# Moving a kernel's stores from ScalarE's queue into SyncE's queue of loads

### What is the reference?

```python
dWd = ((h_lang @ Wdd.T + bdd) * 0.1).reshape(16, 128, 512)
dWu = ((h_lang @ Wdu.T + bdu) * 0.1).reshape(16, 512, 128)
Wd_b = Wd + dWd
Wu_b = Wu + dWu
down = relu(einsum('bld,bnd->bln', x, Wd_b) + bd)     # x: (16, 512, 512)
out = x + einsum('bln,bdn->bld', down, Wu_b) + bu
```

### What does the change do?

All stores are issued by SyncE. Chunk 0's four pieces are put behind the loads of tiles 17, 19, 20 and 22 of the second array; all others follow the last load of weights. Chunk 3 is stored in pieces of 8, 4, 2 and 2 batches. ScalarE issues no stores any more, and its wait for the last slot goes.

```diff
+STORED_BEHIND = {17: 0, 19: 4, 20: 8, 22: 12}
+LAST_STORES = [(0, 8), (8, 4), (12, 2), (14, 2)]
...
         def _(sp):
...
+            def store(c, b, n):
+                sp.wait_ge(out_ready, c * BATCH + b + n)
+                sp.dma_start(out[c, b // GROUP, :, b % GROUP:b % GROUP + n, :],
+                              x_sb[:, c, b:b + n, :]).then_inc(out_stored, 16)
...
             for k in range(10, TILES):
                 load_tile(TILES + k)
+                if k in STORED_BEHIND:
+                    store(0, STORED_BEHIND[k], GROUP // 2)
+            for c in range(1, DCH - 1):
+                for b in range(0, BATCH, GROUP):
+                    store(c, b, GROUP)
+            for b, n in LAST_STORES:
+                store(DCH - 1, b, n)
+            sp.wait_ge(out_stored, 16 * (len(STORED_BEHIND) + (DCH - 2) * BATCH // GROUP + len(LAST_STORES)))
...
         def _(act):
-            def store(c, b, n):
-                act.wait_ge(out_ready, c * BATCH + b + n)
-                act.dma_start(out[c, b // GROUP, :, b % GROUP:b % GROUP + n, :],
-                              x_sb[:, c, b:b + n, :]).then_inc(out_stored, 16)
...
-            for b in range(0, BATCH, GROUP // 2):
-                store(0, b, GROUP // 2)
-
-            act.wait_ge(generated, 2 * TILES - RING)
-            for c in range(1, DCH - 1):
-                for b in range(0, BATCH, GROUP):
-                    store(c, b, GROUP)
-            for b in range(0, BATCH - PAIR, PAIR):
-                store(DCH - 1, b, PAIR)
-            for b in range(BATCH - PAIR, BATCH):
-                store(DCH - 1, b, 1)
-            act.wait_ge(out_stored, 16 * (2 * BATCH // GROUP + (DCH - 2) * BATCH // GROUP + BATCH // PAIR + 1))
```

### What did one profiled run look like?

The page is one execution under the profiler, slowest core; times in us unless marked ns, Lnnn a source line. Parts: engine busy times, 40 slices in busy tenths (PEclk is TensorE's granted clock), DMA queues, the critical chain, the costliest instruction groups (busy, mean ns, idle before and its releaser), DMA issues.

```text
span 247.2 us, 1950 instructions
## 1 busy us (share of the span) xinstructions
PE 199.3 (81%) x768; PEld 56.3 (23%) x768; DVE 128.9 (52%) x194; ACT 11.8 (5%) x17; POOL 0.2 (0%) x4
## 2 busy tenths in 40 slices
PE   0575587656857783889999999999999999999950
PEld 0000011110111110133333333323322222224420
DVE  0165255426442652222244223499898899998860
ACT  0000000000000000061002400400000000000000
POOL 0000000000000000000000000000000000000000
PEclk9999559979995998599999999999999999999995
DMA  6999999999999999999999999999999999999997
GB/s 246 427 423 424 422 422 420 424 423 422 421 424 420 416 426 418 424 424 424 430 414 424 423 423 420 373 404 374 427 423 428 428 424 420 411 440 426 422 410 290
DMA packets 13689, 101.86 MB, mean 412 GB/s; under 512 B 1648, under 2 KB 1648, under 8 KB 2800
## 3 DMA queue, kind: packets, MB, share of 16 engines
q1 hardware_dynamic: 10944, 83.89, 82.0%
q10 hardware_dynamic: 2736, 17.85, 17.2%
HBM read 84.95 MB, written 16.78 MB: 412 GB/s over the span
## 4 chain that ended last, share of the span: by engine, by line
PE 52%; DMA 43%; DVE 1%; issue 0%; SPq 0%
DMA ring<-wdd 34%; PE main_ps L132 18%; PE main_ps L144 18%; PE gen_ps L122 17%; DMA ring<-wdu 9%; DVE x_sb L226 0%; DVE turned L193 0%; DVE neck L200 0%; SPq L93 0%
## 5 line engine op out<-in xcount | busy, mean ns | idle before, releaser
L122 PE MATMUL gen_ps<-ring,small_sb 128*32 128x512 f32 x512 | 79.2, 702 | 37.7 <-DMA ring<-wdd 29.9
L193 DVE STREAM_TRANSPOSE turned<-gen_ps 128x512 f32<-128x512 f32 x64 | 45.8, 716 | 94.6 <-PE gen_ps L122 94.5
L132 PE MATMUL main_ps<-x_sb,neck 128*128 128x512 f32 x128 | 64.9, 637 | 1.5 <-DVE neck L200 1.5
L144 PE MATMUL main_ps<-neck,wu 128*128 128x512 f32 x128 | 60.5, 609 | 0.0
L226 DVE SCALAR_TENSOR_TENSOR x_sb<-main_ps,small_sb,x_sb 128x512 f32<-128x512 f32 x64 | 45.9, 744 | 2.3
L122 PEld LDWEIGHTS gen_ps<-ring,small_sb 128*32 128x32 f32 x512 | 11.1, 115 | 98.4 <-DMA ring<-wdd 64.7
L132 PEld LDWEIGHTS main_ps<-x_sb,neck 128*128 128x128 f32 x128 | 22.6, 194 | 44.7 <-issue 39.5
L144 PEld LDWEIGHTS main_ps<-neck,wu 128*128 128x128 f32 x128 | 22.6, 189 | 38.2 <-issue 21.6
L200 DVE SCALAR_TENSOR_TENSOR wu<-turned,base 128x256 f32<-128x256 f32 x32 | 19.2, 601 | 1.1
L200 DVE SCALAR_TENSOR_TENSOR neck<-turned,base 128x256 f32<-128x256 f32 x32 | 18.9, 590 | 1.1
L242 ACT ACTIVATE neck<-main_ps,small_sb 128x512 f32<-128x512 f32 x16 | 10.5, 689 | 38.7 <-PE main_ps L132 38.7
## 6 DMA issues: line engine op xcount, KB each, us to landing
ring<-wdd SPq DMA_DIRECT2D x32, 1024.0 KB, 10.9
ring<-wdu SPq DMA_DIRECT2D x32, 1024.0 KB, 10.6
x_sb<-x SPq DMA_DIRECT2D x8, 1536.0 KB, 14.2
out<-x_sb ACTq DMA_DIRECT2D x4, 2048.0 KB, 13.4
x_sb<-x SPq DMA_DIRECT2D x4, 1024.0 KB, 15.5
out<-x_sb ACTq DMA_DIRECT2D x4, 1024.0 KB, 10.1
out<-x_sb ACTq DMA_DIRECT2D x7, 512.0 KB, 9.1
wu<-bases ACTq DMA_DIRECT2D x1, 1024.0 KB, 10.0
```

The costliest lines, as they stand in the source:

```text
L122: last = nc.tensor.matmul(gen_ps[g % GEN_BANKS][QUAD * j:QUAD * j + QUAD, :], cond_t, ring[:, g % RING, j * BANK:(j + 1) * BANK], start=Tr ...
L132: mm = nc.tensor.matmul(main_ps[b % ACC_BANKS][:, :], neck[:, b, c * NECK:(c + 1) * NECK], x_sb[:, c, b, :], start=(c == 0), stop=(c == DC ...
L144: nc.tensor.matmul(main_ps[acc_bank_of_up(u)][:, :], wu[:, c % 2, b, :], neck[:, b, :], start=True, stop=True).then_inc(up_done, 1)
L193: nc.vector.transpose(turned[:, g % GEN_BANKS, :], gen_ps[g % GEN_BANKS][:, :])\
```

### How fast was the old version?

| | |
|---|---|
| time, median of 3 runs | 249.1 us (248.95 to 250.18) |
| the profiled execution: time | 248.96 us |
| the profiled execution: span | 247.2 us |
| PE busy | 199.3 us (81%) |
| DVE busy | 128.9 us (52%) |
| moved by DMA | 101.86 MB, mean 412 GB/s |
| SyncE's queue (q1) | 83.89 MB, 82.0% of 16 engines |
| ScalarE's queue (q10) | 17.85 MB, 17.2% of 16 engines |
| loads of weight tiles | 64 of 1,024 KB, 10.9 and 10.6 us to landing (medians for wdd and wdu) |
| chain that ended last | PE 52%, DMA 43% |

### Faster or slower?

New time over old: 1.0052, so slower.

The change made the kernel slower by 0.5%: 251.07 us (median of 22 runs, 249.25 to 252.47) against 249.8 us for the kernel before (median of 22, 248.33 to 251.63), a ratio of 1.0052 with a 95% interval of 1.0031 to 1.0072. That is 1.3 us. The profiled execution took 251.0 us, with a span of 249.2 us, 2.0 us more than the one shown of before. That one, at 248.96 us, was among the quicker of its kernel.

A forecast was written before the change was run, and what follows sets the result against it. The prediction took the transfers to bound the kernel: 249.1 us before, plus 0.4 us for a queue briefly dry in the middle, minus 0.1 us for larger packets, gave 249.4 us, between 247.6 and 251.1 us.

The forecast's parts named there:

- The transfers bound the kernel, and the bytes are the same: Whole kernel: DMA row at 9, most slices about 424 GB/s; the same 101.86 MB take 240.2 of the 247.2 us span.
- The third store waits for the next generation of a tile, and the queue runs dry around 178 us: Middle, 164.8 to 178.7 us: 5.2 MB sent while 5.9 MB can move; brief dry queue unless 0.7 MB in hand; 0.4 us lost.
- Stores behind the last weights rather than beside them leave the same bytes over, so no cost at the end: End: weights may come earlier, bytes left over are the same, 2.2 MB to move from 240 us; the end stays.
- Larger last stores, in larger packets, 0.1 us gained: End: last store 512 KB instead of 256 KB, leaving at the same moment behind the backlog; larger packets gain 0.1 us.
- The dip from 154.5 us on is no matter of stores: Slices at 373, 404 and 374 GB/s, worth 1.8 us; begins ten us ahead of the first store, so not put down to stores.
- The sum: Whole kernel: 249.1 + 0.4 - 0.1 = 249.4 us, no change.
- the strongest way to slower: Around 178 us: nothing in hand at 164.8 us, queue dry for about 2 us, time 251.1 us; slower given 0.27.
- No change within 0.5%: Whole kernel: time within 0.5% of before, chance 0.53, against 0.27 for slower and 0.20 for faster.

### Why the prediction came out a microsecond low

The main cause of the 0.5%: with all stores in SyncE's queue, twice a weight tile and a store are sent one behind the other into that queue while only about 1 MB is pending (issued, with its packets not yet begun: 0.96 MB at 178 us, 1.04 MB at 211 us), and the transfers then move 351 GB/s (180 to 185 us) and 395 and 370 GB/s (210 to 220 us) instead of about 424. That it takes both conditions at these two places is shown from both sides. With all stores in SyncE's queue still, but one store of 1 MB sent earlier at each of the two places, so that about 2 MB was pending, both dips went and the kernel took 248.96 us, 0.999 of before (0.9966 to 1.0014), against 1.0052 (1.0031 to 1.0072) for the change. At the first place that repair also took the store from behind the tile; with a store right behind the tile and 2.06 MB pending, in a kernel with only the first chunk's stores in SyncE's queue, the rate was 423 GB/s. And with the first chunk's stores as late as in the change, but in ScalarE's queue, there was no dip and a ratio of 0.9994 (0.9968 to 1.002), against 1.0057 (1.0023 to 1.0091) with the same stores in SyncE's queue.

- **The transfers bound the kernel, and the bytes are the same: right.** 101.86 MB both times. The last weight tile landed 2.2 us earlier (219.5 against 221.7 us) and the last addition came 0.36 us earlier than before (238.89 against 239.25 us), and the kernel still ended later.
- **The third store waits for the next generation of a tile, and the queue runs dry around 178 us: right in place, wrong in how, and mis-sized.** The step said that 0.7 MB in hand at 164.8 us would keep the queue from running dry. There was 1.24 MB when the tile of 164.2 us was issued, and 0.96 MB was still pending at 178 us: the queue was low, and not dry, when the next tile was issued. The term was 0.4 us; the window of 180 to 185 us moved 351 GB/s where before it moved 424, which is 0.86 us. What the step left out is the queue: it took the lateness for the cost, but the same lateness in ScalarE's queue cost nothing (416 GB/s in that window).
- **Stores behind the last weights rather than beside them leave the same bytes over, so no cost at the end: this step failed.** It asked only whether enough bytes were left at 240 us, and not whether the queue was full at 211 us, where the stores were moved behind the last tile. There the change moved 395 and 370 GB/s in the two windows of 210 to 220 us, a loss of 0.98 us, and with those later stores alone moved to SyncE the kernel was 0.40% slower (ratio 1.004, 1.0007 to 1.0072).
- **Larger last stores, in larger packets, 0.1 us gained: the direction is likely right, the size open.** Alone in ScalarE's queue the larger pieces gave 0.998 (0.9954 to 1.0006). The change stood at 1.0052 of before, and with the small pieces put back at 1.0085 (1.0054 to 1.0117), in another set of runs; the two intervals overlap. So the pieces may have hidden part of what the queue cost.
- **The dip from 154.5 us on is no matter of stores: half right.** It is two dips. The first (377 GB/s at 155 to 160 us) is over before any store; the second (341 GB/s at 165 to 170 us) comes with the first store, at 164.7 us. Both are there with the stores in either queue, so this didn't bear on the forecast.
- **The sum.** It had +0.4 and -0.1 us and gave 249.4 us against 249.1; measured were +1.3 us, against 249.8 us for the kernel before, whose median rose by 0.7 us with more runs. The range of 247.6 to 251.1 us held the 251.07 us with 0.03 us to spare. That this lies next to the 251.1 us of the strongest way to slower is luck: that way had a dry queue for 2 us at one place, and the runs showed a low one at two. No change within 0.5% was thought likelier than slower; the interval, 0.31 to 0.72% slower, lies on both sides of that bound.

What stays open: with the stretch at 211 us filled alone, the dip went but the time did not fall (1.0059, 1.0029 to 1.0089), while with both places filled all of it came back. The two dips' prices don't simply add, or the intervals of about 0.3% hide it; the runs here don't tell. Nor do they show what in the engines makes a tile and a store in one queue stall at low fill, or why at 165 to 170 us all kernels are slow (308 to 367 GB/s), whichever queue the store was in.

### What carries over to other kernels?

Where transfers bound a kernel, look for the moments at which little is pending, not only at the busy share: a DMA row of 9 held both the full rate and 351 GB/s. Before stores are put into the queue of the loads, find for each the time at which it was issued before; if it moves behind a load that waits for something else, try to send it ahead of that load or to leave it in a queue of its own, and look at the rate of that stretch. When a large rearrangement has a part that may help (here the larger last pieces) and parts that cost, run the parts alone: the sum hides both.

### What did the runs show of the hardware that was not expected?

The queue in which a store is issued matters beyond the time of issuing it. The Trainium skill, DMA: Bandwidth & Descriptors, section Issuing engines are not separate DMA queues, says that starting DMAs from several engines at once "will only save the time on the sequencer it takes to initiate the DMA". That all transfers share the 16 engines the traces show too (54.5 and 46.0% of the engines' time for the two queues, 176 to 190 us before). But with chunk 0's stores at the same points of the work the kernel took 249.12 us from ScalarE's queue (0.9994 of before) and 250.77 us from SyncE's (1.0057), and this wasn't time of the sequencer: a store's issue took SyncE 0.43 to 0.95 us, and each time it then had about 1.6 us or more to wait for its next tile. The measurement decides.

In a dip the engines look busy: in the changed kernel the packets of 8 KB mostly took 0.31 us, but of those that began at 182 to 184 us 14 of 69 took over 0.5 us, and of those at 214 to 217 us 28 of 78, up to 1.6 us. A low rate can so stand in a row of 9. And one profile is a weak witness at this scale: the changed kernel with one store sent ahead of the last tiles, and nothing else moved, had a profiled execution of 248.76 us and a median of 250.66 us.
